# Receptance input of batch 0: ScalarE writes the present token's share, and the differences move behind it

### What is the reference?

```python
h = _layer_norm(x, ln1_g, ln1_b)
hh = _time_shift(h)                       # the token before, 0 for the first
k = (h * tm_mk + hh * (1 - tm_mk)) @ Wk.T
v = (h * tm_mv + hh * (1 - tm_mv)) @ Wv.T
r = (h * tm_mr + hh * (1 - tm_mr)) @ Wr.T
...
x = x + jax.nn.sigmoid(r) * wkv @ Wo.T
```

### Which lines change?

For batch 0, the receptance input is no longer made from `delta`. ScalarE writes hT * mix into `mixed` for each chunk, right behind the copy that made that chunk of `hT`; VectorE then adds the token before times (1 - mix), with one instruction per chunk, behind expert 4. The differences, still needed for key and value, are made behind expert 6. The vector 1 - mix is made once at the start. Batch 1 is left as it was.

```diff
@@ -152,6 +152,7 @@
         val_stage = sb("val_stage", [P, MC * H])
         vec = sb("vec", [P, NVEC, KH])
         first_rel = sb("first_rel", [P, KH])
+        former_r = sb("former_r", [P, KH])
         ident = sb("ident", [P, P])
         ident_bf = sb("ident_bf", [P, P], bf16)
         minus_half = sb("minus_half", [P, T])
@@ -296,6 +297,7 @@
         actT_copied = sem("actT_copied")
         first_bf_ready = sem("first_bf_ready")
         hT_copied = sem("hT_copied")
+        r_share_ready = sem("r_share_ready")
         exp_ready = sem("exp_ready")
         comb_all_ready = sem("comb_all_ready")
         act_read_ring = sem("act_read_ring")
@@ -567,6 +569,13 @@
                     a(hT[:, k, 1:S + 1], bank[TR + k][:, :], ACT.Identity, bias=vec[:, offset, k:k + 1],
                       scale=vec[:, gain, k:k + 1]).then_inc(hT_copied, 1)
 
+            def share_r(chunks):
+
+                for k in chunks:
+                    act.wait_ge(hT_copied, k + 1)
+                    a(mixed[:, 0, k, :], hT[:, k, 1:S + 1], ACT.Copy,
+                      scale=vec[:, MIX_R, k:k + 1]).then_inc(r_share_ready, 1)
+
             def keep_inner_norm(q):
 
                 b = BLOCK_OF_LN[q]
@@ -744,8 +753,10 @@
             norm_tile(2, X1, 1)
             expert(1, 2)
             copy_hT(0, G1, B1, [0])
+            share_r([0])
             expert(1, 3)
             copy_hT(0, G1, B1, [1])
+            share_r([1])
             experts(1, 4, 7)
             act.wait_ge(val_loaded, 16)
             a(val_hi[:].rearrange("p m h -> p (m h)"), val_stage[:, :], ACT.Copy).then_inc(val_hi_ready, 1)
@@ -969,6 +980,14 @@
                     dve.wait_ge(delta_ready, KH * 2 * b + k + 1)
                     mix_into(mixed[:, w, k, :], (MIX_R, MIX_K, MIX_V)[w], k).then_inc(mixed_ready, 1)
 
+            def mix_share_r():
+
+                dve.wait_ge(consts_ready, 6)
+                for k in range(KH):
+                    dve.wait_ge(r_share_ready, k + 1)
+                    v.scalar_tensor_tensor(mixed[:, 0, k, :], hT[:, k, 0:S], former_r[:, k:k + 1], mixed[:, 0, k, :],
+                                           ALU.mult, ALU.add).then_inc(mixed_ready, 1)
+
             def key_part(b):
 
                 n = STEP["k", b, 0]
@@ -1082,6 +1101,7 @@
             v.tensor_copy(ident_bf[:, :], ident[:, :]).then_inc(consts_ready, 1)
             dve.wait_ge(vec_loaded, 16)
             v.tensor_scalar(first_rel[:, :], vec[:, FIRST, :], -NO_HISTORY, None, ALU.add).then_inc(consts_ready, 1)
+            v.tensor_scalar(former_r[:, :], vec[:, MIX_R, :], -1.0, 1.0, ALU.mult, ALU.add).then_inc(consts_ready, 1)
             dve.wait_ge(transposed, KH)
             v.tensor_copy(actT_bf[:, 0, 1, :], bank[TR + 1][:, :]).then_inc(first_bf_ready, 1)
             dve.wait_ge(shared_loaded, 16)
@@ -1126,14 +1146,11 @@
             norm_half(2, X1, 1)
             expert(1, 2)
             inner_offset(2)
-            take_delta([0])
-            expert(1, 3)
-            take_delta([1])
-            expert(1, 4)
-            mix(0, 0)
-            expert(1, 5)
+            experts(1, 3, 5)
+            mix_share_r()
+            experts(1, 5, 7)
+            take_delta()
             mix(0, 1)
-            expert(1, 6)
             mix(0, 2)
             expert(1, 7)
             key_part(0)
```

### What did one profiled run look like?

One profiled execution on the slowest core, in us unless ns is written; L12 is line 12 of the kernel. 1 busy time (PEld: TensorE's weight loads), 2 busy tenths in 40 slices (PEclk: granted clock), 3 DMA queues, 4 the chain that ended last, 5 costly groups with the idle time before them and its releaser, 6 DMA issues.

```text
span 195.5 us, 3061 instructions
## 1 busy us (share of the span) xinstructions
PE 183.4 (94%) x1014; PEld 128.9 (66%) x1014; DVE 151.9 (78%) x367; ACT 113.2 (58%) x199; POOL 69.7 (36%) x100
## 2 busy tenths in 40 slices
PE   7689969989898999999999999999999998999994
PEld 2345538944343898898448798898987436874393
DVE  2898887988959989899347999476867996878943
ACT  3268868757597263467547262537874786667500
POOL 3778964251066310600554500455005810041000
PEclk9999999999999999999999999999999999999999
DMA  5999940000000000000000000000000000011003
GB/s 154 290 251 224 407 179 3 2 0 3 0 0 2 2 3 0 0 0 0 0 3 0 0 0 3 2 0 2 3 0 0 0 0 3 0 43 66 0 3 107
DMA packets 4351, 8.59 MB, mean 44 GB/s; under 512 B 496, under 2 KB 2672, under 8 KB 4080
## 3 DMA queue, kind: packets, MB, share of 16 engines
q1 hardware_dynamic: 3328, 6.16, 8.3%
q0 software_dynamic: 720, 2.16, 5.8%
q10 hardware_dynamic: 288, 0.08, 0.2%
HBM read 9.51 MB, written 1.05 MB: 54 GB/s over the span
## 4 chain that ended last, share of the span: by engine, by line
PE 72%; DVE 8%; issue 4%; ACT 2%; DVEq 0%
PE bank L1314 18%; PE bank L1387 11%; PE bank L1372 10%; PE bank L1444 9%; PE bank L1327 8%; PE bank L1358 5%; PE bank L1410 4%; PE bank L1398 4%; PE bank L1281 2%; DVE inner L919 2%; DVE mixed L919 2%; ACT sig_bf L623 1%; ACT hT L567 1%; DVE delta L960 1%; DVE e_inv L963 1%
## 5 line engine op out<-in xcount | busy, mean ns | idle before, releaser
L1327 PE MATMUL bank<-actT_bf,expert_gu 128*128 128x512 bf16 x176 | 42.4, 380 | 2.1 <-DVE inner L919 0.9
L623 ACT ACTIVATE sig_bf<-bank 128x512 bf16<-128x512 f32 x44 | 26.0, 597 | 16.2 <-PE bank L1327 14.2
L1327 PEld LDWEIGHTS bank<-actT_bf,expert_gu 128*128 128x128 bf16 x176 | 15.7, 97 | 24.7 <-DVE inner L919 3.9
L372 POOL TENSOR_TENSOR rstd<-var_eps,minus_half 128x2 f32<-128x2 f32 x16 | 12.0, 748 | 20.3 <-DVE var_eps L843 17.2
L1444 PE MATMUL bank<-val_hi,silu_hi 128*128 128x256 f32 x64 | 18.5, 289 | 0.1
L1444 PE MATMUL bank<-val_hi,silu_lo 128*128 128x256 f32 x64 | 18.1, 283 | 0.0
L1444 PE MATMUL bank<-val_lo,silu_hi 128*128 128x256 f32 x64 | 18.1, 283 | 0.0
L919 DVE TENSOR_TENSOR inner<-sig_bf,bank 128x512 bf16<-128x512 bf16 x22 | 14.8, 682 | 2.3 <-ACT sig_bf L623 2.3
L919 DVE TENSOR_TENSOR mixed<-sig_bf,bank 128x512 bf16<-128x512 bf16 x22 | 14.7, 681 | 1.3 <-ACT sig_bf L623 1.2
L1038 DVE TENSOR_TENSOR inner<-inner,bank 128x512 f32<-128x512 f32 x16 | 10.4, 683 | 6.8 <-ACT inner L689 6.7
L826 DVE BATCH_NORM_STATS2 stats<-X 128x6 f32<-128x256 f32 x32 | 12.0, 416 | 3.1 <-DMA X<-in_x 2.9
(11 more groups left out here) (130 smaller groups left out, 439.5 us busy)
## 6 DMA issues: line engine op xcount, KB each, us to landing
expert_gu<-in_expert_gu POOLq DMA_DIRECT2D x3, 384.0 KB, 5.3
X<-in_key SPq DMA_DIRECT2D x1, 1024.0 KB, 5.9
val_stage<-in_val SPq DMA_DIRECT2D x1, 1024.0 KB, 8.1
result<-X SPq DMA_DIRECT2D x3, 256.0 KB, 2.2
expert_down<-in_expert_down POOLq DMA_DIRECT2D x1, 704.0 KB, 8.1
X<-in_x SPq DMA_DIRECT2D x2, 256.0 KB, 3.5
X<-in_x SPq DMA_DIRECT2D x1, 512.0 KB, 9.5
kv_w<-in_rkv SPq DMA_DIRECT2D x1, 512.0 KB, 4.8
```

The lines of the kernel that those rows point to most:

```text
L372: g.tensor_tensor(rstd[:, q, 0, tiles], var_eps[:, q, 0, tiles], minus_half[:, tiles], ALU.pow).then_inc(rstd_ready, 1)
L623: a(sig_bf[:, n % 2, :], ring_bank(n, 0)[:, :], ACT.Sigmoid).then_inc(act_read_ring, 1)
L1327: last = mm(ring_bank(n, side)[:, :], expert_gu[:, c, side, k, :], actT_bf[:, j % 2, k, :], start=(k == 0), stop=(k == KH - 1))
```

### What were the times without the change?

| | |
|---|---|
| time, median of 3 runs | 197.19 us (197.18 to 197.21) |
| the profiled execution | 197.36 us, span 195.5 us |
| TensorE (PE) | 183.4 us busy, 94% |
| VectorE (DVE) | 151.9 us, 78% |
| ScalarE (ACT) | 113.2 us, 58% |
| GpSimd (POOL) | 69.7 us, 36% |
| granted clock of TensorE | 1.00 of full speed |
| one difference on VectorE (L960) | 0.69 us |
| copies into `hT`, chunk 0 and chunk 1 (L567) | 0.78 and 0.77 us |
| TensorE on expert 7, behind receptance | 53.23 to 54.09 us |

### What did the forecast say?

TensorE was taken as the bound (94% busy), waiting for the receptance mixes; ScalarE to 48.83, product to 49.52, mixes to 50.93 against 49.46, less 0.1 overlap, gave plus 1.3: 198.5 us, between 197.9 and 199.1.

### What happened to the run time?

The kernel now needs 0.71% more time.

| | before | after |
|---|---|---|
| time, median | 197.19 us (197.18 to 197.21) | 198.68 us (198.49 to 198.83) |
| ratio, 95% interval | | 1.0071 [1.0058, 1.0084] |
| profiled execution, span | 197.36 us, 195.5 us | 198.65 us, 196.8 us |
| ScalarE busy | 113.2 us | 114.3 us |
| VectorE busy | 151.9 us | 151.5 us |

Slower by 0.71% (1.49 us between the medians); the whole interval lies above 1. The granted clock is 1.00 in both.

What follows compares the result with a forecast made beforehand.

Steps and rivals of the forecast that it cites:

- ScalarE's chain: ScalarE from 44.68: copy 0.78, write 0.70, sigmoid 0.60, copy 0.77, write 0.70, sigmoid 0.60, ending at 48.83.
- a write put at 0.70 us: Each scaled 128x512 write on ScalarE, sized between a plain pass (0.60) and the copy with vector scale (0.77).
- how much neighbours overlap: Some overlap of ScalarE's passes, said to take 0.1 us off receptance's delay of about 1.4 us.
- VectorE's product and mixes: Behind expert 4's sigmoid: product 0.69 us, to 49.52, then two receptance mixes, 1.41 us, to 50.93; before 49.46.
- The delay of receptance: Receptance on TensorE starts about 1.4 us later, less 0.1 for overlap: plus 1.3 us, which moves the end.
- VectorE's relief: Two differences (1.38 us) leave VectorE's list ahead of the receptance mixes; no gain, since VectorE waited for ScalarE there anyway.
- The rival: ScalarE's writes hide in waits, receptance starts at 48.80, the 0.76 us wait goes: 196.4 us; faster by over 0.2%: 0.05.
- What was moved behind: Work behind the receptance mixes, with key, value and GpSimd's later release: nothing added there and nothing won back.
- VectorE's work up to the end of the key mixes: Two products, two differences and key mixes, about 3.9 us; key ready near 54.8, TensorE there near 55.4.
- GpSimd, forecast nearly 3 us late: GpSimd, released by the value mixes; absorbed by 1.83 us idle before its gain product, which itself moves by 1.3.

### Why was the prediction right?

**Main cause.** The kernel is slower because ScalarE's two new writes (128x512, 0.72 us each) stand ahead of the sigmoids of experts 3 and 4 of batch 1, and VectorE's list has the product that needs expert 4's sigmoid ahead of the receptance mixes. That sigmoid began 1.33 us later (48.03 in place of 46.70), and receptance on TensorE 1.19 us later (50.75 in place of 49.56). With the writes added to the kernel before and nothing else changed, receptance started 6.77 us after the transposes, as in the changed kernel (6.76; before 5.57), and the time was 1.0056 [1.0041, 1.0071] of before. With the writes moved behind expert 4's sigmoid, in a kernel otherwise as changed, it was 1.0000 [0.9990, 1.0009].

**ScalarE's chain, forecast to end at 48.83, ended at 48.61.** The forecast set six passes one behind the other: copy, write, sigmoid of expert 3, copy, write, sigmoid of expert 4. The order was right, and a write put at 0.70 us took 0.72. What it sized wrong is how much neighbours overlap. It took 0.1 us off for that; ScalarE's chain was 0.22 us shorter than the sum of its durations, and VectorE's product and mixes behind it another 0.06, so the mixes ended at 50.65 and not at 50.93. The delay of receptance, forecast as 1.3 us, was 1.19.

**The two writes did not cost the same.** A pass that does not wait for the one before it begins about 0.09 us before that one ends (the first write ends at 45.49 + 0.72 = 46.21, the sigmoid starts at 46.12). A write waits for the copy that it reads and starts 0.03 us after that copy has ended (45.49). So the second write put 0.77 us between the second copy and expert 4's sigmoid (46.60 to 48.03, before 46.04 to 46.70). The first moved expert 3's sigmoid by only 0.57 us (46.12, before 45.55), since before, that sigmoid had waited for TensorE's product until 45.53 and had started 0.09 us after the copy's end. With one write ahead of the sigmoids, receptance came 0.57 us later than in a kernel with the differences moved behind and no write, and with both ahead another 0.74 later. The Trainium skill, "ScalarE: Activation LUTs", section "What ACT_TABLE_LOAD costs", gives 186 ns plus 0.833 ns per element for an ACTIVATE with immediate scale and bias, about 93 ns more for each per-partition operand, and an overlap of about 93 ns between neighbours. By that a pass over 512 elements is an estimated 0.61 us with immediates, 0.71 with one such operand and 0.80 with two; the trace has 0.60 for the sigmoid, 0.72 for the write and 0.77 for the copy into `hT`, and 0.09 of overlap between a write and the sigmoid behind it, so it agrees within 0.03 us. Between a copy and the write that waits for it the trace shows no overlap, and the measurement decides.

**VectorE's relief, forecast to be worth nothing, was worth 0.01 us in the changed kernel.** With the writes added and the differences left in front, receptance started 6.77 us after the transposes, and 6.76 with the differences moved behind. The reason given, that VectorE was waiting for ScalarE there anyway, was not quite so for the kernel before: there, expert 4's product began at 47.45, when the second difference was through, and its sigmoid had ended at about 47.3 (46.70 and 0.60 for one). With the differences moved behind and no write on ScalarE (the present token's share then enters with weight 1), receptance started 0.12 us earlier against the transposes, and the time did not move: 197.18 us, ratio 0.9998 [0.9988, 1.0007]. That 0.12 to 0.15 us, by which the product of before came later than its sigmoid allowed, is why 1.33 us at the sigmoid became 1.19 at receptance. The rival, in which the 0.76 us wait ahead of receptance would vanish for 196.4 us, falls with it: the wait stayed at 0.77 us without any write on ScalarE, and the mixes still came after expert 4's product.

**What was moved behind costs nothing, as forecast.** VectorE's work up to the end of the key mixes was put at about 3.9 us (the durations of its terms add up to 4.17) and took 3.73. The key mixes were to be ready near 54.8 us; the first two of four mixes that began at 52.97 and took 2.73 were through by about 54.4, and key started at 55.29, right behind expert 7. GpSimd, forecast nearly 3 us late, was 2.39 late (55.77 in place of 53.38) and still idled 0.63 us before its gain product. The output projection was late by 1.19 us, as receptance was. In the kernel with both writes behind expert 4's sigmoid, all of this is moved too, and it takes the time of before.

**The time.** 198.5 us was forecast and 198.68 measured, and part of that closeness is luck: the delay of receptance was put 0.11 us too high, and 0.30 us that the forecast had no term for came on top (197.19 + 1.19 would be 198.38). Of the 0.30, about 0.1 arises behind receptance: from its start to the start of the last VectorE operation the changed kernel takes 143.53 us (50.75 to 194.28), before 143.42 (49.56 to 192.98). This is not the writes' place, as four further kernels, with one, both or none of the writes ahead of the sigmoids, show 143.51 to 143.56, also those that take the time of before; what makes it was not settled. The remaining 0.2 is between the profiled executions (197.36 and 198.65, 1.29 us apart) and the medians (1.49 apart). The ratio's interval leaves 1.14 to 1.66 us for the whole.

### What carries over to other kernels?

Work moved to an engine that is busy for only 58% of the span (ScalarE) still cost 1.19 us of its 1.44, since the sigmoids that the other engines needed next stood behind it: ask what the engine has to deliver next, and put new work behind that. Against the same kernel without writes, the two writes cost 1.31 us ahead of the sigmoids and 0.10 behind expert 4's. The 1.38 us of differences taken from VectorE gave 0.12 us with no write on ScalarE and 0.01 with both ahead. When a chain on one engine is summed, count each pass of 128x512 by its distance to the next pass and not by its duration of 0.72 us: 0.63 where the next one waits for nothing in it, and 0.03 more than the duration where it does.

### What did the runs show of the hardware?

Two things of the sums were not expected. A ScalarE pass that waits for the pass right before it loses the 0.09 us of overlap and starts 0.03 us after that one's end, so a dependent pair costs more than an independent one: the second write, a pass of 0.72 us, made the way from the copy into `hT` to the sigmoid 0.77 us longer (1.43 in place of 0.66). And TensorE took up receptance 0.10 us after VectorE's last write of its input, the same in all six kernels. That told what the wait was for in the kernel with both writes behind, where the profile named a sigmoid; with one write ahead and one behind, the profile itself named the mixes.
